# Four graph layers on eight cores: every engine's written-out order and all PSUM banks replaced by a newly planned set

## The chip, the cores and the metric

One Trainium2 chip, all 8 cores, one launch. Each core works on its own eighth of the batch; the cores exchange nothing. The metric is the device time in microseconds of the slowest core. Lower is better. A profiled execution lists a span for each core, which is the time from its first to its last instruction.

## The reference

The batch has 64 graphs of 128 nodes with 256 features each, and an adjacency matrix `adj` of 128 x 128 for each graph. Four layers follow each other, each with a residual and a layer norm with ReLU ahead:

```
h = relu(layernorm(x)); x = x + L0(h, adj)   # softmax-like: adj * exp(q k^T), rows normed, times value
h = relu(layernorm(x)); x = x + L1(h, adj)   # H = sum_k T^k h Wk[k] + bk[k], T = normed(adj * exp(leaky(si + sj)))
h = relu(layernorm(x)); x = x + L2(h, adj)   # softmax over columns where adj > 0.5, times h W, then ELU
h = relu(layernorm(x)); x = x + L3(h, adj)   # w = sum_m (q k^T * adj), softmax over nodes, times v
```

## The kernel before

A core has 8 graphs, held as 4 pairs (index `p`) of 2 graphs (index `j`). Work on a pair is a chain through five engines: GpSimd or VectorE norms the rows (`normed`), TensorE transposes them into a PSUM bank (`turn0` to `turn3`, one per layer), ScalarE writes the ReLU of it rounded to a short form (`hi`, into `h_hi`), VectorE the rest of the rounding (`lo`, into `h_lo`), and TensorE multiplies both parts with weights that are split in the same way (`w_hi`, `w_lo`). A product is therefore issued as a `_hi` part (operand high, with both weight parts) and a `_lo` part. Products of this kind are all recorded at line 68.

The steps named further on, with the engine and, where a row shows them, the line in the program before:

- TensorE, layer 0: `turn0`; `keyq` (query and key in one, 8 products high and 4 low); `val0` (value, 4 high and 2 low for each graph); `score0` (L1147); `mix0` (attention times value, L1153, 3 products for each graph). `attention1` (L1268) makes two weight columns.
- ScalarE: `upper_v0` (L658) rounds the first value weights as soon as their load lands; `exp0` (L682) is the exponential of the scores; `att0_up` (L686) the rounded attention.
- VectorE: `lower_v0` (L1668) is the rest of that rounding of the value weights, two operands in SBUF; `lower_hop10` (L1864) and `lower_hop2` (L1860) the same for layer 1; `penalty` (L1775); `stat0`, `aggr0` (L1695, L1699) mean and variance; `outv` (L1825) the last sums into the output.
- GpSimd: `mom0`, `negmean0`, `rstd0` (L425, L422, L429) finish the norm's numbers of a pair, `norm0_1` (L433) applies them to the second graph; `xb` (L438) adds the value bias into `x`; `att0` (L441) multiplies by the adjacency, `att0_rest` (L445) takes the rest of its rounding; `lower_wh` (L493) and `lower_vqk` (L496) are weight roundings for layers 2 and 3; `trans` (L465) scales layer 1's transition matrix, and `norm1` (L460) norms for layer 1.
- SyncE issues all loads in one order, then the stores. A load of `x` for each pair, the weights in three pieces, `adj` and its transpose for each pair.

No scheduler runs on the chip: each engine works through its own list in the order in which the program is written, with `wait_ge` on semaphores between engines. Those lists, and the table of PSUM banks at the head (lines 32 to 61), were written by a planner outside this program; when a bank is used again, the list has waits for the readers of what it held.

Of the kernel before, what the change touches and what calls it, by code (L numbers as in the profile page):

```python
# [31 lines left out]
WARM_BANK = 5  # L32
KQW_BANK = 1
SMALL0_BANK = 3
VBIAS_BANK = 7
COLS1_BANK = 6
COLS2_BANK = 0
TURN0_BANK = (0, 7, 7, 1)
TURN1_BANK = (0, 5, 0, 5)
TURN2_BANK = (2, 2, 3, 6)  # L40
TURN3_BANK = (0, 2, 3, None)
KEYQ_BANK = (2, 2, 6, 4)
SCORE0_BANK = (5, 2, 7, 5)
SJROW_BANK = (0, 0, 7, 2)
TRANST_BANK = (5, 3, 1, 7)
WH1ROW_BANK = (5, 6, 1, 5)
W3ROW_BANK = (2, 0, 0, None)
ADJK_BANK = (0, 3, 3, None)
MIX2_BANK = (2, 2, 3, 1)
VAL0_BANK = (0, 3, 5, 2)  # L50
MIX0_BANK = (2, 0, 6, 4)
HOP2_BANK = (3, 6, 3, 4)
HOP10_BANK = (1, 0, 6, 4)
WH_BANK = (3, 0, 6, 0)
VQK_BANK = (6, 4, 1, 3)
# [16 lines left out]
def graph_layers_kernel(nc: bass.Bass, x_in, adj_in, adjT_in, weights_in, setup_in, turned_in, hop_bias_in,  # L72
# [8 lines left out]
    with ExitStack() as ctx:  # L81
# [3 lines left out]
        def sem(name):  # L85
            return ctx.enter_context(nc.semaphore(name))
# [115 lines left out]
        s_pool_constants = sem("pool_constants")  # L202
        s_mom0 = sem("mom0")
# [3 lines left out]
        s_att0_rest = sem("att0_rest")  # L207
        s_mom1 = sem("mom1")
# [8 lines left out]
        s_out = sem("out")  # L217
        s_weights_upper = sem("weights_upper")
        s_hi0 = sem("hi0")
        s_keyq_out = sem("keyq_out")  # L220
# [51 lines left out]
        s_qk_lo = sem("qk_lo")  # L272
        s_adjkf = sem("adjkf")
# [32 lines left out]
        s_colrstd3 = sem("colrstd3")  # L306
# [7 lines left out]
        s_colrstd3f = sem("colrstd3f")  # L314
# [7 lines left out]
        def _(sync):  # L322
# [49 lines left out]
            sync.wait_ge(s_pool_constants, 4)  # L372
# [12 lines left out]
            sync.wait_ge(s_out, 1)  # L385
            do_store(0, 1)
            do_store(0, 0)
            sync.wait_ge(s_outv, 1)
            do_store(2, 0)
            sync.wait_ge(s_out, 2)  # L390
            do_store(1, 1)
            do_store(1, 0)
# [10 lines left out]
        def _(pool):  # L403
# [17 lines left out]
            def do_negmean0(p):  # L421
                last = pool.tensor_scalar(negmean0[:, p], moments0[:, p, :, 0], -1.0, 1.0, ALU.mult, ALU.mult)  # L422

# [24 lines left out]
            def do_negmean1(p):  # L448
                last = pool.tensor_scalar(negmean1[:, p], moments1[:, p, :, 0], -1.0, 1.0, ALU.mult, ALU.mult)

# [41 lines left out]
            def do_lower_wh():  # L492
                last = pool.tensor_tensor(w_lo[:, :, WH:WH + D], w_all[:, :, WH:WH + D], w_hi[:, :, WH:WH + D].bitcast(F32), ALU.subtract)  # L493

            def do_lower_vqk():
                last = pool.tensor_tensor(w_lo[:, :, VQK:W_COLS], w_all[:, :, VQK:W_COLS], w_hi[:, :, VQK:W_COLS].bitcast(F32), ALU.subtract)  # L496

            do_set_minus_half()
# [30 lines left out]
            do_mom0(2)
            pool.wait_ge(s_mom0, 4)  # L530
# [1746 lines left out]
```

## Time and profile before

| | us |
|---|---|
| median of 3 runs | 94.71 (94.4 to 94.8) |
| the profiled execution | 95.38 |
| its span, slowest core (core 3) | 93.6 |
| the spans of the other seven cores | 91.9 to 92.3 |
| core 3, busy: TensorE products / VectorE / ScalarE / GpSimd | 86.7 / 64.5 / 60.1 / 49.5 |

The profiled execution lies 0.67 us above the median of the timed runs. Its own time is 1.78 us above the span of its slowest core.

### The profile page before, as it was taken

The page shows a single profiled execution, that of the slowest core. Times are in us where ns is not written, and L with a number is a line of the kernel's source. Part 1 is how long each engine was busy: PE and PEld are TensorE (multiplying, and loading weights), DVE is VectorE, ACT ScalarE, POOL GpSimd, SP SyncE. Part 2 cuts the span into 40 slices and gives each one's busy share as a digit, 9 for nine tenths or more (in the row PEclk, how much of TensorE's full clock was granted, in tenths as well). Part 3 has the DMA queues.
Part 4 walks back from the last instruction along what each step waited for, and adds up shares of the span by engine and source line. Part 5 has one row for each costly group of instructions (what it writes and reads, how often), then busy time and mean ns, then how long its engine had stood idle before and what let it go on. Part 6 is the DMA issues. An engine that isn't in the chain of part 4 may idle for free.

```text
span 93.6 us, 1815 instructions; the slowest of 8 cores (91.9 to 93.6 us)
## 1 busy us (share of the span) xinstructions
PE 86.7 (93%) x602; PEld 79.4 (85%) x602; DVE 64.5 (69%) x239; ACT 60.1 (64%) x187; POOL 49.5 (53%) x92
## 2 busy tenths in 40 slices
PE   5989949999989999999999999999999999999940
PEld 4758939999879999988989998898998988999920
DVE  0424699599939869479681481667759669969890
ACT  5004504899795584655355958939999899894510
POOL 1081657889999987675921234080750734444400
PEclk9999999999999999999999999999999999999995
DMA  1969999981000000000000000000000000003044
GB/s 27 251 166 283 245 242 309 262 268 42 0 0 0 0 0 7 7 0 0 0 0 0 7 0 0 0 0 0 0 0 7 4 0 0 0 4 112 7 165 171
DMA packets 4294, 6.05 MB, mean 65 GB/s; under 512 B 438, under 2 KB 2748, under 8 KB 4284
## 3 DMA queue, kind: packets, MB, share of 16 engines
q1 hardware_dynamic: 4284, 5.92, 23.1%
q8 instruction: 5, 0.08, 0.4%
q14 instruction: 5, 0.04, 0.2%
HBM read 4.87 MB, written 1.05 MB: 63 GB/s over the span
## 4 chain that ended last, share of the span: by engine, by line
PE 70%; DMA 9%; POOL 5%; ACT 5%; DVE 5%; SPq 2%; issue 1%; DVEq 0%; POOLq 0%
PE psum L68 39%; DMA w_all<-weights_in 9%; PE psum L1093 6%; PE psum L1208 4%; PE psum L1153 3%; POOL att L441 3%; PE psum L1158 2%; DVE w_lo L1668 2%; PE psum L1147 2%; PE psum L1193 2%; PE psum L1213 2%; POOL x L438 1%; PE psum L1224 1%; POOL att_rest L445 1%; PE psum L1173 1%; ACT w_hi L791 1%
## 5 line engine op out<-in xcount | busy, mean ns | idle before, releaser
L68 PE MATMUL psum<-w_hi,h_hi 128*128 128x258 f32 (+4 forms) x84 | 26.2, 330 | 1.4 <-DVE w_lo L1668 1.4
L68 PE MATMUL psum<-w_lo,h_hi 128*128 128x258 f32 (+4 forms) x84 | 24.8, 312 | 0.0
L68 PE MATMUL psum<-w_hi,h_lo 128*128 128x258 f32 (+4 forms) x84 | 19.4, 326 | 0.0
L68 PEld LDWEIGHTS psum<-w_hi,h_hi 128*128 128x128 f32 x84 | 15.9, 189 | 2.4 <-DVE w_lo L1668 1.5
L68 PEld LDWEIGHTS psum<-w_lo,h_hi 128*128 128x128 f32 x84 | 15.9, 190 | 0.4
L68 PEld LDWEIGHTS psum<-w_hi,h_lo 128*128 128x128 f32 x84 | 12.7, 190 | 0.2
L662 ACT ACTIVATE h_hi<-psum 128x512 fp32r<-128x512 f32 x4 | 2.3, 596 | 9.4 <-PE psum L1126 9.4
L1099 PE MATMUL psum<-ones_r 128*128 128x512 f32 x16 | 6.7, 579 | 1.0 <-DVE ones_r L1652 1.0
L473 POOL TENSOR_TENSOR rstd<-squares,minus_half 128x2 f32<-128x2 f32 x4 | 2.8, 696 | 9.1 <-ACT y L722 9.1
L485 POOL TENSOR_SCALAR leaky<-leaky,suminv 128x128 f32<-128x128 f32 x8 | 3.2, 412 | 7.2 <-DVE suminv L1783 7.2
L1099 PEld LDWEIGHTS psum<-ones_r 128*128 128x128 f32 x16 | 4.6, 296 | 2.1 <-DVE ones_r L1652 1.0
L438 POOL TENSOR_TENSOR x<-x,value_bias 128x512 f32<-128x512 f32 x4 | 5.3, 1316 | 1.3 <-DVE normed L1703 1.3
L1093 PE MATMUL psum<-hop_upper,transT_upper 128*128 128x256 f32 x16 | 5.1, 316 | 0.0
L460 POOL TENSOR_SCALAR normed<-x,negmean,rstd 128x256 f32<-128x256 f32 x8 | 4.6, 579 | 0.4
L1758 DVE SCALAR_TENSOR_TENSOR x<-psum,x 128x256 f32<-128x256 f32 x8 | 3.1, 423 | 2.3 <-PE psum L1093 2.3
L1695 DVE BATCH_NORM_STATS2 stats<-x 128x6 f32<-128x256 f32 x8 | 2.9, 411 | 2.7 <-DMA x<-x_in 2.7
L1208 PE MATMUL psum<-h,leaky 128*128 128x256 f32 x16 | 4.7, 387 | 0.0
L742 ACT ACTIVATE h<-psum,rstd 128x256 f32<-128x256 f32 x8 | 3.8, 495 | 1.1 <-PE psum L68 1.1
L1093 PE MATMUL psum<-hop_upper,transT_rest 128*128 128x256 f32 x16 | 4.5, 281 | 0.0
L1093 PE MATMUL psum<-hop_rest,transT_upper 128*128 128x256 f32 x16 | 4.5, 280 | 0.0
L489 POOL TENSOR_TENSOR y<-y,x 128x512 f32<-128x512 f32 x2 | 2.4, 1184 | 3.9 <-ACT y L771 3.9
L68 PE MATMUL psum<-h_hi,w_hi 128*128 128x256 f32 x16 | 4.3, 306 | 0.1
(187 smaller groups left out, 269.9 us busy)
## 6 DMA issues: line engine op xcount, KB each, us to landing
x<-x_in SPq DMA_DIRECT2D x4, 256.0 KB, 7.1
y_out<-y SPq DMA_DIRECT2D x8, 128.0 KB, 1.9
w_all<-weights_in SPq DMA_DIRECT2D x1, 770.0 KB, 7.8
w_all<-weights_in SPq DMA_DIRECT2D x1, 642.0 KB, 8.8
w_setup<-setup_in SPq DMA_DIRECT2D x2, 262.5 KB, 4.4
adjT<-adjT_in SPq DMA_DIRECT2D x4, 128.0 KB, 7.7
w_turned<-turned_in SPq DMA_DIRECT2D x2, 256.0 KB, 6.5
adj<-adj_in SPq DMA_DIRECT2D x4, 128.0 KB, 8.0
```

Of the source, the lines that this page charges most:

```text
L68: last = pe.matmul(out, a, b, start=(start and n == 0), stop=(stop and n == len(steps) - 1), skip_group_check=seeded)
L438: last = pool.tensor_tensor(x[:, p], x[:, p], value_bias[:, 0:1, :].broadcast_to([P, G, D]), ALU.add)
L441: last = pool.tensor_tensor(att0[:, p], att0[:, p], adjT[:, p], ALU.mult)
L460: last = pool.tensor_scalar(normed[:, p, j, 0:D], x[:, p, j], negmean1[:, p, j:j + 1], rstd1[:, p, j:j + 1], ALU.add, ALU.mult)
L485: last = pool.tensor_scalar(att2[:, p, j], att2[:, p, j], suminv2[:, p, j:j + 1], 1.0, ALU.mult, ALU.mult)
L742: last = act.activation(wh_sb[:, p, j], wh(p)[:, j, 0:D], ACT.Identity, scale=rstd2[:, p, j:j + 1])
L1093: last = pe.matmul(out, a[:, p, j], b[:, p, j], start=False, stop=(a is transT_rest), skip_group_check=True)
L1099: last = pe.matmul(warm[:, :], ones_r[:, :], ones_r[:, 0:1].broadcast_to([P, 2 * D]), start=True, stop=True)
L1153: last = pe.matmul(mix0(p)[:, j, 0:D + 2], a[:, p, j], b[:, p, j], start=(b is val0_upper and a is att0_upper), stop=(a is att0_rest))
L1208: last = pe.matmul(mix2(p)[:, j], att2[:, p, j], wh_sb[:, p, j], start=True, stop=True)
L1695: last = vec.bn_stats(stats0[:, p, j], x[:, p, j])
L1758: last = vec.scalar_tensor_tensor(x[:, p, j], hop10(p)[:, j, D:2 * D], 0.0, x[:, p, j], ALU.max, ALU.add, accum_out=total2[:, p, j:j + 1])
```

## The change

The lists of all five engines and the table of banks are replaced. The work is the same: the same products, the same sizes, the same 16 warming products. Semaphores are added where a new neighbour needs one (`negmean0`, `negmean1`, `h0`, `weights_lower_late`, `v_lo`) and two are dropped. The core of the diff, where the functions themselves are untouched but for an added increment:

```diff
@@ GpSimd's list
+            do_zero_ident()
             do_set_minus_half()
-            do_zero_ident()
+            do_zero_hop_rows()
+            pool.wait_ge(s_pool_constants, 1)
+            do_set_ident()
             pool.wait_ge(s_aggr0, 2)
-            do_negmean0(0)
             do_mom0(0)
...
-            pool.wait_ge(s_weights_upper, 6)
-            do_lower_wh()
-            pool.wait_ge(s_weights_upper, 7)
-            do_lower_vqk()
...
@@ SyncE's list
-            sync.wait_ge(s_pool_constants, 4)
+            sync.wait_ge(s_pool_constants, 3)
             do_load_hops(0)
...
@@ the end of TensorE's list
             do_w3rowf(3, 0)
-            do_v_hi(3, 0)
+            pe.wait_ge(s_scaled3, 4)
             pe.wait_ge(s_w3f, 2)
             do_w3rowf(3, 1)
...
             do_sum3f(3, 1)
+            do_v_hi(3, 1)
+            do_v_lo(3, 1)
@@ the end of VectorE's list
             vec.wait_ge(s_soft3f, 2)
+            vec.wait_ge(s_v_lo, 2)
             do_outv(3, 1)
```

At the end, the last value product `v(3,1)` stands behind the two sums `sum3f` (L1262 before), where before both `v` came ahead of them, and VectorE's last `outv` waits for it.

Three places in the lists. First GpSimd in layer 0, from the norms of pairs 2 and 3 to `att0_rest` of pair 1; `x` is `xb`, `att0` the product with the adjacency, and each row is one instruction unless a count stands at its end. Before:

```order
L433 TENSOR_SCALAR normed<-x,negmean0,rstd0 128x256 x2
L438 TENSOR_TENSOR x<-x,value_bias 128x512
L441 TENSOR_TENSOR att0<-att0,adjT 128x256
L438 TENSOR_TENSOR x<-x,value_bias 128x512
L441 TENSOR_TENSOR att0<-att0,adjT 128x256
L445 TENSOR_TENSOR att0_rest<-att0,att0_upper 128x256 x2
L493 TENSOR_TENSOR w_lo<-w_all,w_hi 128x2x256
L496 TENSOR_TENSOR w_lo<-w_all,w_hi 128x2x384
```

The same place of the changed program:

```order
L437 TENSOR_SCALAR normed<-x,negmean0,rstd0 128x256
L445 TENSOR_TENSOR att0<-att0,adjT 128x256
L442 TENSOR_TENSOR x<-x,value_bias 128x512
L449 TENSOR_TENSOR att0_rest<-att0,att0_upper 128x256
L437 TENSOR_SCALAR normed<-x,negmean0,rstd0 128x256
L445 TENSOR_TENSOR att0<-att0,adjT 128x256
L442 TENSOR_TENSOR x<-x,value_bias 128x512
L449 TENSOR_TENSOR att0_rest<-att0,att0_upper 128x256
L442 TENSOR_TENSOR x<-x,value_bias 128x512
```

Before, all four `xb` stood ahead of the first `att0_rest`: these two, and two more (L438, a row with x2) ahead of the norms of pairs 2 and 3. Now one does, a second stands ahead of `att0_rest` of pair 1, and none among the norms. The two weight roundings left this place.

Second, where they went: GpSimd in layer 1 of the changed program, between the norms of pair 2, `trans` of pair 1 (`alpha`) and the norms of pair 3.

```order
L465 TENSOR_SCALAR normed<-x,negmean1,rstd1 128x256 x2
L502 TENSOR_TENSOR w_lo<-w_all,w_hi 128x2x384
L457 TENSOR_SCALAR vareps1<-moments1 128x2
L461 TENSOR_TENSOR rstd1<-vareps1,minus_half 128x2
L470 TENSOR_SCALAR alpha<-alpha,rowinv1 128x128
L453 TENSOR_SCALAR negmean1<-moments1 128x2
L470 TENSOR_SCALAR alpha<-alpha,rowinv1 128x128
L465 TENSOR_SCALAR normed<-x,negmean1,rstd1 128x256 x2
L474 TENSOR_SCALAR normed<-x,negtotal2 128x256 x2
L498 TENSOR_TENSOR w_lo<-w_all,w_hi 128x2x256
L470 TENSOR_SCALAR alpha<-alpha,rowinv1 128x128 x2
```

`lower_vqk` (L502) now stands ahead of pair 1's `trans` and pair 3's norms, `lower_wh` (L498) ahead of pair 2's `trans`.

Third, TensorE's first products of layer 0, right behind `keyq_hi` of pair 0, before (the first row is a small sum of biases, the `ident,normed` row is `turn0` of pair 1):

```order
L1116 MATMUL psum<-w_setup,ones_r 128x8
L68 MATMUL psum<-w_hi,h_hi 128x258
L68 MATMUL psum<-w_lo,h_hi 128x258
L68 MATMUL psum<-w_hi,h_hi 128x258
L68 MATMUL psum<-w_lo,h_hi 128x258
L1126 MATMUL psum<-ident,normed 128x128 x2
L68 MATMUL psum<-h_lo,w_hi 128x256 x4
```

and in the changed program:

```order
L1120 MATMUL psum<-w_setup,ones_r 128x8
L68 MATMUL psum<-h_lo,w_hi 128x256 x4
L68 MATMUL psum<-w_hi,h_hi 128x258
L68 MATMUL psum<-w_lo,h_hi 128x258
L68 MATMUL psum<-w_hi,h_hi 128x258
L68 MATMUL psum<-w_lo,h_hi 128x258
L1130 MATMUL psum<-ident,normed 128x128 x2
```

The four low products of `keyq` (`h_lo,w_hi`) moved ahead of the first value product, which is the one that waits for `lower_v0`.

## Rows read from the trace of the kernel before

**Rows 1.** Cores: us from first to last instruction, mean granted clock.
```profile
core 0: 92.3 us, clock 0.992
...
core 3: 93.6 us, clock 0.987
```

**Rows 2.** Busy us of core 0 in two windows: PE, PEld, DVE, ACT, POOL, clock, DMA.
```profile
26.00:60.00 34.00, 33.98 (x249) 31.44 (x248) 23.12 (x83) 22.38 (x68) 19.59 (x40) 1.00 0.01 1
60.00:88.00 28.00, 27.93 (x196) 25.54 (x195) 22.31 (x102) 23.32 (x90) 12.07 (x21) 1.00 0.04 14
```

**Rows 3.** TensorE's waits on core 0: us in total, times, longest.
```profile
PE psum L1153 <- POOL att_rest L445: 0.7, 1, 0.7
PE psum L1126 <- DVE normed L1703: 0.3, 1, 0.3
```

**Rows 4.** TensorE's waits on core 3, which also has the second of rows 3.
```profile
PE psum L68 <- DVE w_lo L1668: 1.4, 1, 1.4
...
PE psum L1153 <- POOL att_rest L445: 0.4, 1, 0.4
```

**Rows 5.** Core 3 in order of time: start us, us, engine, line.
```profile
11.66 1.82 DVE L1668 TENSOR_TENSOR w_lo<-w_all,w_hi 128x514 fp32r<-128x514 f32 x1 [0.55 <-ACT w_hi L658]
11.67 1.26 POOL L438 TENSOR_TENSOR x<-x,value_bias 128x512 f32<-128x512 f32 x1
...
13.54 0.39 PE L68 MATMUL psum<-w_hi,h_hi 128*128 128x258 f32 x1 [1.36 <-DVE w_lo L1668]
```

**Rows 6.** The same place on core 0.
```profile
10.87 0.69 DVE L1668 TENSOR_TENSOR w_lo<-w_all,w_hi 128x514 fp32r<-128x514 f32 x1
10.99 1.15 POOL L433 TENSOR_SCALAR normed<-x,negmean,rstd 128x256 f32<-128x256 f32 x1
```

**Rows 7.** GpSimd on core 0 at the first norm.
```profile
4.63 0.19 POOL L422 TENSOR_SCALAR negmean<-moments 128x2 f32<-128x2 f32 x1 [3.67 <-DVE moments L1699]
...
5.15 0.29 POOL L417 TENSOR_SCALAR_AFFINE_SELECT ident<-ident 128x128 f32<-128x128 f32 x1
```

**Rows 8.** GpSimd on core 0, 12 to 19 us.
```profile
12.12 2.53 POOL L438 TENSOR_TENSOR x<-x,value_bias 128x512 f32<-128x512 f32 x2
14.71 0.19 POOL L425 TENSOR_SCALAR vareps<-moments 128x2 f32<-128x2 f32 x1
...
17.15 1.13 POOL L433 TENSOR_SCALAR normed<-x,negmean,rstd 128x256 f32<-128x256 f32 x2
```

**Rows 9.** VectorE and GpSimd on core 0, 18 to 23 us.
```profile
18.34 1.21 DVE L1864 TENSOR_TENSOR w_lo<-w_all,w_hi 128x1024 fp32r<-128x1024 f32 x1
18.43 2.26 POOL L438 TENSOR_TENSOR x<-x,value_bias 128x512 f32<-128x512 f32 x1
...
22.56 0.69 DVE L1860 TENSOR_TENSOR w_lo<-w_all,w_hi 128x512 fp32r<-128x512 f32 x1
```

**Rows 10.** Chain that ended last on core 0: start us, us, engine, line.
```profile
20.65 0.79 POOL att L441
...
23.84 0.69 POOL att_rest L445
```

**Rows 11.** TensorE on core 0 at the first `mix0`.
```profile
24.58 0.39 PE L1153 MATMUL psum<-val_upper,att_upper 128*128 128x258 f32 x1 [0.69 <-POOL att_rest L445]
...
25.76 0.64 PE L68 MATMUL psum<-h_lo,w_hi 128*128 128x256 f32 x4
```

**Rows 12.** GpSimd on core 0 after the first `att0_rest`.
```profile
25.18 1.30 POOL L493 TENSOR_TENSOR w_lo<-w_all,w_hi 128x512 fp32r<-128x512 f32 x1
26.43 1.86 POOL L496 TENSOR_TENSOR w_lo<-w_all,w_hi 128x768 fp32r<-128x768 f32 x1
```

**Rows 13.** GpSimd's waits in layer 1, core 3.
```profile
POOL negmean L449 <- DVE moments L1729: 2.1, 2, 1.1
...
POOL alpha L465 <- DVE rowinv L1746: 1.9, 2, 1.5
```

**Rows 14.** The end of TensorE's and VectorE's work on core 3.
```profile
89.22 0.78 PE L1262 MATMUL psum<-expcol,ones_r 128*128 128x1 f32 x4
...
90.32 0.87 DVE L1825 SCALAR_TENSOR_TENSOR y<-psum,soft,x 128x256 f32<-128x256 f32 x2
```

More of the change, by code:

```diff
@@ L29 @@
 S_WK, S_WQ, S_BQ, S_A1, S_BK, S_BV1, S_A2, S_VB, S_TERMS, S_COLS = 0, 256, 512, 513, 515, 516, 518, 520, 521, 525
[L32 to L46, printed above, removed]
-W3ROW_BANK = (2, 0, 0, None)
[L48 to L55, printed above, removed]
+WARM_BANK = 7
+KQW_BANK = 0
+SMALL0_BANK = 5
+VBIAS_BANK = 4
+COLS1_BANK = 1
+COLS2_BANK = 4
+TURN0_BANK = (6, 6, 5, 0)
+TURN1_BANK = (0, 2, 5, 2)
+TURN2_BANK = (6, 3, 5, 0)
+TURN3_BANK = (2, 1, 3, None)
+KEYQ_BANK = (7, 0, 4, 5)
+SCORE0_BANK = (1, 7, 2, 6)
+SJROW_BANK = (4, 1, 3, 5)
+TRANST_BANK = (5, 4, 3, 0)
+WH1ROW_BANK = (0, 3, 1, 2)
+W3ROW_BANK = (2, 0, 0, None)
+ADJK_BANK = (2, 0, 3, None)
+MIX2_BANK = (1, 3, 3, 1)
+VAL0_BANK = (2, 2, 6, 3)
+MIX0_BANK = (2, 2, 5, 4)
+HOP2_BANK = (0, 6, 6, 4)
+HOP10_BANK = (2, 0, 6, 6)
+WH_BANK = (1, 4, 4, 1)
+VQK_BANK = (6, 4, 1, 6)
 QK_BANK = (None, None, None, 6)
@@ L202, in graph_layers_kernel @@
         s_pool_constants = sem("pool_constants")
+        s_negmean0 = sem("negmean0")
         s_mom0 = sem("mom0")
@@ L422, in do_negmean0 @@
                 last = pool.tensor_scalar(negmean0[:, p], moments0[:, p, :, 0], -1.0, 1.0, ALU.mult, ALU.mult)
+                last.then_inc(s_negmean0, 1)
             def do_mom0(p):
@@ L666, in do_h0 @@
                 last = act.activation(h0[:, p], turn0(p), ACT.Relu)
+                last.then_inc(s_h0, 1)
             def do_keyq_out(p):
@@ L1412, in _ @@
             do_hop10_lo(0, 0)
+            pe.wait_ge(s_load_wt[1], 16)
+            pe.wait_ge(s_x1, 8)
+            do_attention2()
+            pe.wait_ge(s_norm1, 5)
+            pe.wait_ge(s_transT_rest, 1)
+            do_turn1(2, 0)
+            do_hop1_t(0, 0)
+            pe.wait_ge(s_norm1, 6)
+            do_turn1(2, 1)
+            do_hop1_t(0, 1)
+            do_hop10_hi(1, 0)
+            pe.wait_ge(s_hop2_rest, 2)
             pe.wait_ge(s_hi1, 3)
+            do_hop2_hi(2, 0)
+            do_hop10_lo(1, 0)
@@ L1504, in _ @@
+            do_wh_lo(1, 1)
+            pe.wait_ge(s_att2, 1)
+            do_mix2(0, 0)
+            do_wh_lo(1, 0)
+            pe.wait_ge(s_hop1_rest, 3)
+            do_hop0_t(2, 0)
+            pe.wait_ge(s_att2, 2)
+            pe.wait_ge(s_wh_out, 2)
+            do_mix2(0, 1)
+            do_hop0_t(2, 1)
+            pe.wait_ge(s_trans, 7)
+            do_transT(3, 0)
+            pe.wait_ge(s_x2, 5)
+            do_hop10_hi(3, 0)
             pe.wait_ge(s_wh_cols, 3)
             do_wh1row(1, 0)
+            pe.wait_ge(s_wh_cols, 4)
@@ L2202, in _ @@
             do_soft3(1)
+            vec.wait_ge(s_expcol3, 3)
+            do_colrstd3(2)
             vec.wait_ge(s_adjkf, 1)
```

892 lines of the change are left out of this document (438 added, 454 removed).

## Prediction

> **What bounds the kernel now.** Read the cores first, then TensorE's busy time by window, then its waits, and last the rows on either side of each wait. Seven cores end between 91.9 and 92.3 us, and core 3 alone at 93.6 [rows 1]. On core 0, which stands for the seven, TensorE is busy 33.98 of the 34 us from 26 to 60, and 27.93 of the 28 us up to 88 [rows 2]. No other engine is full there: ScalarE has 23.32 of 28, VectorE 22.31. So from 26 us to its last stretch the program takes as long as TensorE's products take, and the change has the same products. What is left to win are TensorE's waits ahead of 26 us, and what lies behind its work at the end. On core 0 the waits are 0.3 and 0.7 us [rows 3], on core 3 they are 1.4 (1.36 in the row) and 0.4 [rows 4, 5] and the same 0.3, that is 1.0 and 2.1 us. The wait for the first constants, about 1 us on every core, stays.
>
> Does an early wait pass through to the end? Core 3 waits 1.1 us more than core 0 and ends 1.3 us later [rows 1, 3, 4]. It passes nearly whole, in either direction.
>
> **Core 3's wait for the value weights.** VectorE's `lower_v0` took 1.82 us there, and 0.69 on core 0 [rows 5, 6]. The difference, 1.13, is a GpSimd instruction: on core 3 `xb` was started at 11.67 and ran 1.26 us, and `lower_v0`, put down at 11.66, ended only some 0.55 us behind it. On core 0 `lower_v0` came first, and GpSimd's norm, started 0.12 us later, took 1.15. Which of the two goes first hangs on the landing of a load. In the new list GpSimd has no `xb` ahead of `att0` of pair 0, so behind its norm of pair 1 nothing stands there for `lower_v0` to meet. From 11.66 it is over at 11.66 + 0.69 = 12.35. TensorE was through with its earlier products at 13.54 - 1.36 = 12.18; it now has the four low `keyq` products there as well, about 4 x 0.13 = 0.5 us (nine products of such a size lie between 24.58 and 25.76, 0.13 each [rows 11]), and starts about 0.3 us earlier (next part): 12.4. The wait of 1.36 is gone and nothing takes its place. Bounds: 0 to 0.5 us left, if the load is as late again.
>
> **The first norm.** GpSimd ran `negmean0` and the selection for `ident` ahead of `rstd0` of pair 0. Their starts lie 0.26 us before the instructions that follow (4.63 to 4.89, by the second row 5.15 to 5.41), so 0.52 us of GpSimd's way leaves [rows 7]. TensorE waited 0.3 us there on both cores [rows 3], and gets no more than that: -0.3. The zeroing of `hop_rows` also goes ahead, which lets SyncE issue its later loads sooner; I cost this at nothing, since the loads that the early stages wait for stand ahead of it in the same list.
>
> **The wait at `mix0`.** On core 0 the wait of 0.69 is for `att0_rest` of pair 0, which ends a GpSimd chain [rows 10, 11]. Before it GpSimd has run all four `xb`; two of them take 2.53 us together, and the norms of pairs 2 and 3 start only when they are over, at 14.71 [rows 8]. Both are put behind. With one `xb` less again ahead of `att0_rest` of pair 0, that wait goes: -0.7 on core 0, -0.4 on core 3.
>
> The next thing late is `att0_rest` of pair 1, for which `mix0` of pair 1 waits. TensorE comes to it as follows: before, it was through at 24.58 - 0.69 = 23.89; the new list leaves out `keyq_hi(3)` (8 products), and has two `mix0` of pair 0 (6) and one and a half `val0` of pair 2 (8) more ahead of this point: +6 x 0.13 = 0.8, and -0.3 for the first norm, so about 24.3. GpSimd: its norm of pair 2 started at 17.15 and loses about 0.9 us of `xb` and of the wait behind it (14.71 against about 13.8), so 16.3; norm 0.56 (half of 1.13), then `att0` 0.79, `xb` 1.27, `att0_rest` 0.69, norm 0.56, and again 0.79, 1.27, 0.69 [rows 8, 10]: 6.6 us, to 22.9. But VectorE has `lower_hop10` and `lower_hop2` in the same stretch, 1.21 and 0.69 us [rows 9]; and one row shows what happens then: `xb` issued 0.09 us behind `lower_hop10` took 2.26 in place of 1.27, as if it stood still meanwhile. With both in full, 22.9 + 1.9 = 24.8. The new wait lies between 0 (none meets) and 0.9 (both meet, and `exp0` of pair 1 comes 0.4 late); I take 0.4 on core 0 and 0.2 on core 3, whose TensorE comes later by part of its late load.
>
> The Trainium skill, page SBUF — State Buffer, section "Who interferes with whom", states that VectorE with two operands in SBUF and a GpSimd instruction that reads SBUF exclude each other for the whole instruction, and that issue order decides who blocks. Rows 5, 6 and 9 agree with it in both directions (1.82 against 0.69; 2.26 against 1.27). It speaks against this change in one place, since by it both roundings would push GpSimd's chain to 24.8; if they ran side by side, the chain would be over at 22.9 and the sum would be 0.4 us lower.
>
> **Layer 1 and later.** `lower_wh` and `lower_vqk`, 1.30 and 1.86 us, ran in one block from 25.18 on [rows 12]; now they stand among the norms and `trans` of layer 1. GpSimd waited there up to 1.1 us before a norm and 1.5 before a `trans` [rows 13], 4.0 us in four waits, so that most of 3.16 us fits in. Behind them queue `rstd1` of pair 3 and `trans` of pairs 1 and 2, and behind these TensorE's `transT` and `turn1`. I take 0.2 us of new waits for this and all later reorderings together; bounds 0 (before there was 0.02 + 0.07 in two windows) and 1.6 (half of 3.16 uncovered).
>
> **The end.** `v(3,1)` moves behind `sum3f`, six products of 0.13: 0.8 us from about 89.6. The last `outv`, second of the two that start at 90.32 and take 0.87 together [rows 14], started near 90.75 before; now it waits for products that end near 90.8 with their latency: +0.1 (0 to 0.4). The order of the stores costs nothing, as the last one is the same.
>
> **Sum.** Core 3: 93.6 - 2.1 + 0.2 + 0.2 + 0.1 = 92.0. Core 0: 92.3 - 1.0 + 0.4 + 0.2 + 0.1 = 92.0. The profiled execution takes 1.78 us beyond its slowest core: 93.8. Against its own 95.38 that is -1.6; against the median of 94.71 it is -0.9, because in the timed runs the slowest core must have been nearer to the other seven (94.71 - 1.78 = 92.9). Predicted: **93.8 us**, 1.0% below the median. I take 0.5% (0.47 us) as the least difference that a measurement of this kernel tells from none.
>
> **Rivals.** *Nothing new waits.* Core 0 ends at 92.3 - 1.0 = 91.3, core 3 at 91.5, so 93.3. For it: not one wait from 26 us on in the old lists [rows 2]. Against it: `att0_rest` of pair 1. Chance 0.22.
>
> *The meeting moves.* Some core again has a VectorE rounding behind a GpSimd add on the way to TensorE, for instance `lower_hop2` ahead of `x1` of pair 0, or `lower_hop10` behind `xb` of pair 0. One such meeting costs 1.13 [rows 5, 6]: 92.0 + 1.1 + 1.78 = 94.9, no change that can be told. The change would then not do what it says. For it: new neighbours are there. Against it: on seven of eight cores the old meeting fell out well. Chance 0.25.
>
> *Slower.* `lower_vqk` stands in front of `rstd1(3)` and `trans` of pair 1. If GpSimd's spare time has gone, because TensorE and VectorE now come earlier with what it waits for, its 1.86 us and then the 1.30 of `lower_wh` go into `transT` and `turn1`. It decides from where more than 1.4 of the 3.16 us are uncovered (92.0 + 1.4 + 1.78 = 95.2, 0.5% above). With half of it, 1.6, the time is 95.4. For it: GpSimd is the engine that ended the waits ahead of 26 us. Against it: its 4.0 us of waits [rows 13]. Chance 0.13.
>
> **How the numbers follow.** The forecast, 93.4 to 94.5 with its own bounds, has 0.40. Faster by over 0.5% is below 94.24: three quarters of the forecast (0.30), the first rival (0.22), a little of the second (0.05): 0.57. Within 0.5%: a quarter of the forecast (0.10) and most of the second rival (0.18): 0.28. Slower: the third (0.13) and the rest of the second: 0.15. The range runs from 93.1, which is just below the first rival, to 95.2, where the slower case begins.
>
> **What would show it.** In the changed kernel `lower_v0` should take about 0.7 us on every core, the wait for `normed` at `turn0` be under 0.1, and core 3 no longer stand out. TensorE should have one wait of some tenths for `att0_rest`, at `mix0` of pair 1 and not of pair 0, and be busy 33.8 of 34 us from 26 to 60. The forecast is wrong if TensorE waits in total more than 1 us between 26 and 88, or if a wait for GpSimd's `alpha` or a norm of layer 1 appears; or if `lower_v0` meets the norm of pair 1 and is late again.

## The result, and the profile after

The changed kernel takes 93.41 us (median of 10 runs, 93.29 to 94.31), the kernel before on the same chip 94.62. The ratio is 0.989 (95% interval 0.986 to 0.992): 1.1% faster. Run once more, beside later experiments, it took 93.39, ratio 0.986 (0.982 to 0.990). Ratios leave out the executions that fell into a slower state; the medians are of all executions. The forecast was 93.8 with 93.1 to 95.2. The profiled execution took 93.32 us, 1.9 more than its longest span.

For the comparison every core's span is cut at four instructions that both kernels have: the start of the first `turn0` on TensorE; the start of TensorE's last `sum3`, the column sum of pairs 0 to 2; the end of VectorE's last `outv`; and the end of the span. The pieces are differences between rows of the trace. **T** is the second, **tail** the third.

| | before, us | after, us |
|---|---|---|
| first `turn0` starts | 6.53 to 6.90 | 6.06 to 6.75 |
| T | 78.5 to 78.8, core 3 80.05 | 77.1 to 77.8 |
| tail | 4.33 to 4.35 | 4.56 to 4.57 on four cores, 5.01 to 5.44 on the other four |
| last store, to the end of the span | 2.25 to 2.62 | 2.17 to 2.95 |

On core 0 this is 6.63 + 78.73 + 4.35 + 2.60 = 92.3 before and 6.31 + 77.55 + 4.57 + 2.95 = 91.4 after. The cores of the changed kernel, for [rows 1] (us, mean granted clock): core 3 has lost 2.3 us and no longer stands out.

```profile
core 0: 91.4 us, clock 0.997
...
core 3: 91.3 us, clock 0.974
...
core 6: 91.4 us, clock 0.974
```

Busy time of core 0 in the two windows of [rows 2] (TensorE, its weight loads, VectorE, ScalarE, GpSimd, clock, DMA). Nothing new waits in layer 1: TensorE has no gap. GpSimd is up from 19.59 to 22.73. The two weight roundings are 3.15 of that; 2.34 of them lay behind 26 us before as well. The rest is mainly an `xb` (1.29) and one more `rstd` of layer 2 (0.7), which came into this window.

```profile
26.00:60.00 34.00, 34.00 (x253) 32.09 (x252) 23.68 (x85) 22.20 (x69) 22.73 (x42) 1.00 0.01 1
60.00:88.00 28.00, 27.23 (x187) 24.96 (x185) 22.49 (x106) 23.24 (x88) 10.93 (x18) 1.00 0.06 20
```

TensorE's waits, for [rows 3, 4]. Core 0 has, beside that for the first constants, only two waits in the tail, as all cores have (what waits, for what: us, count, us of the longest):

```profile
PE psum L1263 <- DVE w_terms L1849: 0.3, 1, 0.3
PE psum L1267 <- ACT expcol L781: 0.3, 1, 0.3
```

Core 2 is the only one with a listed wait for `att0_rest`, and it is for pair 1 (L1157 is `mix0`). With cores 3 and 7 it also waits 0.2 to 0.5 us at the first `turn0` (L1130), where the prediction wanted under 0.1; core 6 waits 0.26 for `keyq_sb` at a score.

```profile
PE psum L1157 <- POOL att_rest L449: 0.3, 1, 0.3
PE psum L1130 <- DVE normed L1718: 0.2, 1, 0.2
```

For [rows 5], the same place on core 3 (start us, us, engine, line). Behind the norm of pair 1 GpSimd has nothing:

```profile
10.29 0.55 POOL L437 TENSOR_SCALAR normed<-x,negmean,rstd 128x256 f32<-128x256 f32 x1
```

and VectorE's `lower_v0` (L1683) takes 0.68 us there; on the eight cores it is 0.68 to 0.69.

```profile
10.91 0.68 DVE L1683 TENSOR_TENSOR w_lo<-w_all,w_hi 128x514 fp32r<-128x514 f32 x1
```

For [rows 8, 9, 10], GpSimd's chain on core 0 to `att0_rest` of pair 1:

```profile
16.94 0.73 POOL L445 TENSOR_TENSOR att<-att,adjT 128x256 f32<-128x256 f32 x1
17.63 1.28 POOL L442 TENSOR_TENSOR x<-x,value_bias 128x512 f32<-128x512 f32 x1
19.98 0.73 POOL L449 TENSOR_TENSOR att_rest<-att,att_upper 128x256 fp32r<-128x256 f32 x1 [1.07 <-ACT att_upper L684]
...
21.92 1.73 POOL L442 TENSOR_TENSOR x<-x,value_bias 128x512 f32<-128x512 f32 x1
23.61 0.74 POOL L449 TENSOR_TENSOR att_rest<-att,att_upper 128x256 fp32r<-128x256 f32 x1
```

VectorE's `lower_hop10` beside the first addition, and `lower_hop2` (L1873) beside the second:

```profile
17.90 2.10 DVE L1877 TENSOR_TENSOR w_lo<-w_all,w_hi 128x1024 fp32r<-128x1024 f32 x1 [1.20 <-ACT w_hi L789]
...
21.78 0.73 DVE L1873 TENSOR_TENSOR w_lo<-w_all,w_hi 128x512 fp32r<-128x512 f32 x1
```

And TensorE's first product of `mix0` of pair 1:

```profile
24.50 0.36 PE L1157 MATMUL psum<-val_upper,att_upper 128*128 128x258 f32 x1
```

`att0_rest` of pair 1 ends at 24.35, and `mix0` starts 0.15 behind that. On all eight cores the distance is 0.14 to 0.15, as in the run further on in which this wait is plainly listed ("with less between `mix0` of pair 0 and of pair 1"). So TensorE does wait for `att0_rest` of pair 1 on every core. Between the starts of the product before and of `mix0` lie 0.28 us on core 0 and 0.26 to 0.57 on the eight, where neighbours of this size stand 0.12 apart: the wait costs 0.16 on core 0 and 0.14 to 0.45 on the eight. Most of it is not listed, because the modelled end of the product before covers it, and it counts as busy.

The meeting that the prediction feared is there twice. `lower_hop10` took 1.29 to 2.37 us on the eight cores, 1.21 where it went first [rows 9]; no wait of TensorE for it is listed. `xb` of pair 1 takes 1.73 to 1.75 on every core in place of 1.28, beside `lower_hop2`, and these 0.45 us lie on the chain to `att0_rest` of pair 1. `att0` of pair 0 starts at 16.94; in [rows 10] at 20.65.

The tail, for [rows 14], on core 5: `sum3f` (L1267), the six products of `v(3,1)` (first and fifth row shown) and the last `outv`.

```profile
85.90 0.78 PE L1267 MATMUL psum<-expcol,ones_r 128*128 128x1 f32 x4 [0.29 <-ACT expcol L781]
86.54 0.36 PE L68 MATMUL psum<-w_hi,h_hi 128*128 128x256 f32 x1
...
87.10 0.39 PE L68 MATMUL psum<-w_hi,h_lo 128*128 128x256 f32 x2
...
87.60 0.48 DVE L1839 SCALAR_TENSOR_TENSOR y<-psum,soft,x 128x256 f32<-128x256 f32 x1 [0.27 <-PE psum L68]
```

The same on core 6:

```profile
86.22 0.98 PE L1267 MATMUL psum<-expcol,ones_r 128*128 128x1 f32 x4 [0.29 <-ACT expcol L781]
87.06 0.56 PE L68 MATMUL psum<-w_hi,h_hi 128*128 128x256 f32 x1
...
88.06 0.63 PE L68 MATMUL psum<-w_hi,h_lo 128*128 128x256 f32 x2
88.80 0.48 DVE L1839 SCALAR_TENSOR_TENSOR y<-psum,soft,x 128x256 f32<-128x256 f32 x1 [0.94 <-PE psum L68]
```

And the window of both, columns as above, core 5 first:

```profile
86.00:88.00 2.00, 1.48 (x10) 1.19 (x10) 1.73 (x10) 0.20 (x1) 0.00 (x0) 1.00 0.54 182
...
86.00:88.00 2.00, 1.77 (x8) 1.69 (x9) 1.64 (x10) 0.37 (x2) 0.00 (x0) 0.65 0.58 194
```

On core 5 the granted clock stays at 1.00, and the last `outv` waits 0.27 us for the moved products. On core 6 it falls to the lower level (0.5, that is 1.2 GHz) from 86.6 us on, the products stand 0.21 us apart in place of 0.12, and `outv` waits 0.94.

### The profile page after: what moved, and what is told of

Same layout as the page of the kernel before. It is cut to its first block, busy times and chain, and to the rows that moved or that the text cites. A ratio compares the mean times of both kernels' runs of the same rounds, so it can differ in the third digit from the quotient of the medians.

```text
span 91.4 us, 1823 instructions; the slowest of 8 cores (90.4 to 91.4 us)
## 1 busy us (share of the span) xinstructions
PE 86.6 (95%) x602; PEld 80.2 (88%) x602; DVE 62.8 (69%) x239; ACT 59.9 (66%) x187; POOL 48.5 (53%) x92
## 4 chain that ended last, share of the span: by engine, by line
PE 74%; DMA 11%; SPq 6%; ACT 3%; DVE 2%; issue 1%; DVEq 0%
PE psum L68 42%; DMA w_all<-weights_in 11%; PE psum L1097 6%; PE psum L1212 4%; PE psum L1157 4%; PE psum L1151 3%; PE psum L1162 2%; PE psum L1197 2%; SPq L327 2%; PE psum L1217 1%; PE psum L1228 1%; SPq L355 1%; ACT w_hi L789 1%; PE psum L1267 1%; PE psum L1182 1%; PE psum L1173 1%
## 5 line engine op out<-in xcount | busy, mean ns | idle before, releaser
L68 PE MATMUL psum<-w_hi,h_hi 128*128 128x258 f32 (+4 forms) x84 | 26.8, 335 | 0.0
L1103 PE MATMUL psum<-ones_r 128*128 128x512 f32 x16 | 5.9, 532 | 1.0 <-DVE ones_r L1667 1.0
L470 POOL TENSOR_SCALAR alpha<-alpha,rowinv 128x128 f32<-128x128 f32 x8 | 2.9, 370 | 3.8 <-DVE rowinv L1761 3.7
L429 POOL TENSOR_SCALAR vareps<-moments 128x2 f32<-128x2 f32 x4 | 0.8, 191 | 7.8 <-DVE moments L1714 7.7
L668 ACT ACTIVATE keyq_sb<-psum,vectors 128x256 f32<-128x256 f32 x8 | 3.3, 468 | 2.3 <-PE psum L68 2.3
L1773 DVE SCALAR_TENSOR_TENSOR x<-psum,x 128x256 f32<-128x256 f32 x8 | 3.2, 422 | 2.4 <-PE psum L1097 2.3
L651 ACT ACTIVATE w_hi<-psum 128x514 fp32r<-128x514 f32 x1 | 0.6, 600 | 6.5 <-PE psum L1108 6.5
L1802 DVE SCALAR_TENSOR_TENSOR x<-psum,x 128x256 f32<-128x256 f32 x8 | 3.4, 421 | 2.0 <-ACT normed L753 2.0
L1151 PE MATMUL psum<-h,keyq_sb 128*128 128x128 f32 x32 | 4.5, 278 | 0.3 <-ACT keyq_sb L668 0.3
```

What stands on the lines that cost most here:

```text
L68: last = pe.matmul(out, a, b, start=(start and n == 0), stop=(stop and n == len(steps) - 1), skip_group_check=seeded)
L668: last = act.activation(keyq_sb[:, p, m], keyq(p)[:, m], ACT.Identity, bias=vectors[:, m:m + 1])
L1103: last = pe.matmul(warm[:, :], ones_r[:, :], ones_r[:, 0:1].broadcast_to([P, 2 * D]), start=True, stop=True)
L1151: last = pe.matmul(score0(p)[:, j], keyq_sb[:, p, c, N * j:N * (j + 1)], h0[:, p, c, N * j:N * (j + 1)], start=(c == 0), stop=(c == C - 1))
L1773: last = vec.scalar_tensor_tensor(x[:, p, j], hop10(p)[:, j, D:2 * D], 0.0, x[:, p, j], ALU.max, ALU.add, accum_out=total2[:, p, j:j + 1])
L1802: last = vec.scalar_tensor_tensor(x[:, p, j], mix2(p)[:, j], 0.0, x[:, p, j], ALU.max, ALU.add)
```

## The experiments

The theory at this point: the order of GpSimd's list made the gain, the additions (`xb`) behind `att0` above all. The rival: an edit of one list does little, and TensorE's own new order made it. First a ladder from the kernel before upwards, then single parts of the changed kernel undone. Ratios are to the kernel before on the same chip. The diffs show the calls that moved; the waits and semaphores that go with them are left out.

**The additions alone, in the kernel before.**

```diff
-            do_xb(0)
-            do_xb(1)
...
-            do_xb(3)
             do_att0(0)
-            do_xb(2)
-            do_att0(1)
+            do_xb(0)
             do_att0_rest(0)
+            do_att0(1)
+            do_xb(1)
             do_att0_rest(1)
+            do_xb(2)
+            do_xb(3)
             do_lower_wh()
             do_lower_vqk()
```

> The kernel before with one edit: GpSimd's four bias additions (xb) leave the norms of layer 0 and go behind att0 of pairs 0 and 1 and behind att0_rest of pair 1, all else as before. T is the time from TensorE's first turn0 to its last sum of layer 3's columns (sum3), 78.5 to 78.8 us on seven cores before, 77.1 to 77.8 in the changed kernel. Theory (the order of GpSimd's list ahead of att0_rest made most of the gain): TensorE's wait of 0.7 us at mix0 of pair 0 goes, a wait of 0 to 0.4 for att0_rest of pair 1 may follow it, T is 77.9 to 78.2, no core has a lower_v0 over 0.8 us, and the time is 93.9 to 94.2. Rival (the order and neighbours of TensorE's own products made the gain): in TensorE's old order mix0 of pair 1 stands right behind that of pair 0, so the 0.7 us move there whole, T stays at 78.5 to 78.8 and the time at 94.5 to 94.7.

98.68 us, ratio 1.043 (1.040 to 1.046): 4% slower, which neither theory had. Its core 5, TensorE's waits (in brackets; L1150 is `mix0`, L1155 `turn1`):

```profile
26.16 0.39 PE L1150 MATMUL psum<-val_upper,att_upper 128*128 128x258 f32 x1 [1.49 <-POOL att_rest L445]
...
33.54 0.44 PE L1155 MATMUL psum<-ident,normed 128*128 128x128 f32 x2 [1.74 <-POOL normed L460]
```

GpSimd on the same core:

```profile
19.73 0.73 POOL L441 TENSOR_TENSOR att<-att,adjT 128x256 f32<-128x256 f32 x1 [1.94 <-ACT att L679]
...
28.57 1.27 POOL L493 TENSOR_TENSOR w_lo<-w_all,w_hi 128x512 fp32r<-128x512 f32 x1
29.80 1.82 POOL L496 TENSOR_TENSOR w_lo<-w_all,w_hi 128x768 fp32r<-128x768 f32 x1
```

The wait of 0.7 at `mix0` of pair 0 is gone on every core, as the theory said, but it moved to pair 1, as the rival said, and grew to 1.49. `att0` of pair 0 starts at 19.73, 1.07 earlier than in the kernel before on this core. What keeps it from starting earlier stands in GpSimd's first row: the engine now has nothing to do for 1.94 us, until ScalarE's `exp0` of pair 0 (`att`). The additions had filled that time for nothing; behind `att0` they are late by as much, and push the two weight roundings into the norms of layer 1, where TensorE waits 1.74 more. T is 81.6 on this core, and 82.3 to 83.1 on the others. These differ in the clock behind the long wait. The window 36 to 40 us on core 0:

```profile
36.00:40.00 4.00, 4.00 (x26) 4.00 (x26) 3.16 (x10) 1.37 (x4) 2.79 (x5) 0.71 0.03 8
```

and on core 5:

```profile
36.00:40.00 4.00, 4.00 (x32) 3.76 (x31) 3.93 (x12) 1.94 (x6) 2.84 (x6) 1.00 0.03 8
```

**And GpSimd's head.**

```diff
+            do_zero_hop_rows()
+            do_set_ident()
             pool.wait_ge(s_aggr0, 2)
-            do_negmean0(0)
             do_mom0(0)
-            do_set_ident()
             do_rstd0(0)
+            do_negmean0(0)
             do_norm0_1(0)
-            do_zero_hop_rows()
```

> The one before and a second edit: GpSimd selects ident and zeroes hop_rows before it waits for the first moments, and negmean0 stands behind rstd0. Theory: the first turn0 starts at 6.1 to 6.4 us where it started at 6.5 to 6.9, T is that of the run with the additions alone, the time 0.3 us below it (93.6 to 93.9). Rival: the warming products ahead of turn0 end late enough on the slowest core to take the gain back, the time is within 0.1 us of the run with the additions alone.

99.07 us, ratio 1.048 (1.045 to 1.052). The first `turn0` starts at 6.4 to 6.6 (6.6 to 7.1 in the run ahead), so that step works. The time doesn't show it: T is 81.8 to 83.3, and which cores fall in clock differs from run to run by more than 0.3 us.

**And the weight roundings in layer 1.**

```diff
-            do_lower_wh()
-            do_lower_vqk()
...
             do_norm1(2, 1)
             do_trans(0, 0)
             do_trans(0, 1)
+            do_lower_vqk()
...
             do_norm2p(0, 1)
+            do_lower_wh()
```

> The two before and a third edit: lower_vqk goes behind the norms of pair 2 in layer 1 and lower_wh behind the first norms of layer 2, as in the changed kernel. Theory: both lie in GpSimd's waits, T changes by less than 0.1 us, or falls by up to 0.2 as the first trans comes earlier; no wait of TensorE for alpha or a norm over 0.2 us. Rival (the slower case of the prediction): over half of the 3.16 us is uncovered, T grows by 0.5 to 1.6 us and TensorE waits at turn1, transT or turn2.

95.61 us, ratio 1.011 (1.008 to 1.014): 3.5 us back. T is 80.1 to 80.5. The wait at `turn1` is gone and no clock fell behind it. What is left on core 0:

```profile
PE psum L1154 <- POOL att_rest L448: 1.5, 1, 1.5
...
PE psum L1094 <- DVE transT_rest L1752: 0.7, 1, 0.7
```

The theory had T within 0.2 us and no wait over 0.2. T fell by about 2 us, and the second of these waits is 0.7: `lower_vqk` meets VectorE's masking of `alpha` in layer 1 (rows of the next run, below), which holds up `transT_rest`.

**And the scores of pair 0 earlier.** The trace of the changed kernel suggests what was missing: its `exp0` of pair 0 starts at 15.1 us, where the kernel before has 18.9.

```diff
 TensorE
+            do_score0(0, 0)
+            do_score0(0, 1)
             do_keyq_hi(1)
             do_keyq_lo(1)
             do_val0_hi(1, 1)
-            do_score0(0, 0)
-            do_score0(0, 1)
 ScalarE
             do_kbias(0)
+            do_exp0(0, 0)
+            do_exp0(0, 1)
             do_upper_hop10()
             do_keyq_out(1)
             do_upper_hop2()
-            do_exp0(0, 0)
-            do_exp0(0, 1)
             do_hi0(2)
+            do_att0_up(0)
             do_hi0(3)
...
             do_exp0(1, 1)
-            do_att0_up(0)
```

> The kernel before with four edits: the three of the run with additions, head and weights (95.6 us, T 80.1 to 80.5, a wait of 1.5 us for att0_rest of pair 1), and the scores of pair 0 earlier, as in the changed kernel: TensorE has score0 of pair 0 ahead of keyq_hi of pair 1, and ScalarE has exp0 of pair 0 ahead of upper_hop10, and att0_up of pair 0 ahead of the second hi0. Theory (new: what makes room for the additions is that exp0 of pair 0, 18.9 us before and 15.1 in the changed kernel, releases GpSimd's chain earlier): att0 of pair 0 starts at 17.5 to 18.5 instead of 19.7, the wait of 1.5 us falls to 0 to 0.4, T is 78.4 to 79.0, the time 94.0 to 94.5. Rival (the chain is limited by GpSimd's own work, the additions among it, and exp0 is covered): the wait stays over 1 us and the time above 95.2.

95.55 us, ratio 1.009 (1.006 to 1.012): no better than the run ahead. The first half of the theory held. `att0` starts at 17.52 and the wait for `att0_rest` is 0.5 in place of 1.5. The second half fell. GpSimd on core 0:

```profile
17.52 0.74 POOL L444 TENSOR_TENSOR att<-att,adjT 128x256 f32<-128x256 f32 x1
18.23 1.33 POOL L441 TENSOR_TENSOR x<-x,value_bias 128x512 f32<-128x512 f32 x1
...
40.92 1.87 POOL L500 TENSOR_TENSOR w_lo<-w_all,w_hi 128x768 fp32r<-128x768 f32 x1
```

VectorE beside it:

```profile
18.35 2.29 DVE L1867 TENSOR_TENSOR w_lo<-w_all,w_hi 128x1024 fp32r<-128x1024 f32 x1
...
41.43 1.51 DVE L1744 CUSTOM_DVE_ANT_0 alpha<-leaky,adj 128x128 f32<-128x128 f32 x1
```

And TensorE's waits:

```profile
PE psum L1094 <- DVE transT_rest L1753: 0.7, 1, 0.7
...
PE psum L1154 <- POOL att_rest L448: 0.5, 1, 0.5
PE psum L68 <- DVE val_rest L1715: 0.5, 1, 0.5
```

The earlier addition now meets `lower_hop10`, 2.29 us, and in VectorE's old list `val_rest` of pair 1 is queued behind it: a new wait of 0.5. In the changed kernel the same meeting is there and its list has room behind it. This is the rival "the meeting moves", on a list that wasn't made for it.

**The changed kernel with two additions back ahead of the norms.**

```diff
             do_norm0_1(1)
+            do_xb(0)
+            do_xb(1)
             do_mom0(3)
...
             do_att0(0)
-            do_xb(0)
...
             do_att0(1)
-            do_xb(1)
```

> The changed kernel with xb of pairs 0 and 1 put back behind the norm of pair 1, ahead of the norms of pairs 2 and 3. Theory: the norm of pair 2 comes some 1.7 to 2.5 us later (15.4 in the changed kernel), TensorE waits 0.4 to 0.8 us at turn0 of pair 2 and not at mix0, T grows by about 0.5, the time to 93.8 to 94.1. Rival (the place of the additions is worth nothing in the new lists): GpSimd's own wait of 1.9 us for ScalarE's att0_up ahead of the first att0_rest takes it up, T stays at 77.1 to 77.8 and the time at 93.3 to 93.5.

Ratio 1.044 (1.040 to 1.047), 98.97 us: the theory's side, with a price far above it. On core 4, VectorE:

```profile
18.06 0.41 DVE L1721 TENSOR_SCALAR normed<-x,moments,rstd 128x256 f32<-128x256 f32 x1 [3.09 <-POOL rstd L433]
...
18.59 0.68 DVE L1730 TENSOR_TENSOR val_rest<-psum,val_upper 128x512 fp32r<-128x512 f32 x1
```

and TensorE behind it:

```profile
19.33 0.39 PE L68 MATMUL psum<-w_hi,h_hi 128*128 128x258 f32 x1 [2.22 <-DVE val_rest L1730]
21.42 0.65 PE L1133 MATMUL psum<-ident,normed 128*128 128x128 f32 x2 [0.89 <-POOL normed L437]
```

Not only the norm of pair 2 is late, but also `rstd0` of pair 3, for which VectorE's norm waits 3.09 us, and `val_rest` of pair 0 stands behind that norm in VectorE's list. So the additions do have to be behind, in these lists.

**The changed kernel with `exp0` of pair 0 late.**

```diff
-            do_exp0(0, 1)
-            do_exp0(0, 0)
             do_h0(1)
             do_upper_hop10()
             do_upper_hop2()
+            do_exp0(0, 1)
+            do_exp0(0, 0)
             do_keyq_out(1)
```

> The changed kernel with one edit on ScalarE: exp0 of pair 0 stands behind upper_hop10 and upper_hop2, for whose weights a load lands near 16.7 us. Theory (as in the run beside it): exp0 ends at 19 where it ended at 15.7, GpSimd's att0 of pair 0 starts near 19.2 instead of 16, both att0_rest come 2 to 3 us later, TensorE waits 2 to 3 us in total for att0_rest, and with what a lower clock behind such a wait takes the time is 95.5 to 97.5. Rival (in the changed kernel GpSimd waits 1.9 us for att0_up in any case, so exp0 has that much room): the wait is under 1 us and the time under 94.4.

Ratio 1.034 (1.028 to 1.041), 98.49 us. The order of two instructions on ScalarE is worth more than the whole gain. The place was another than expected. No core lists a wait for `att0_rest`; TensorE stops for 1.5 to 2.6 us at `attention1`, whose bank held the scores that `exp0` reads (core 0):

```profile
18.66 1.84 PE L1273 MATMUL psum<-w_setup,w_turned 128*128 128x2 f32 x8 [2.17 <-ACT att L680]
```

**The changed kernel with less between `mix0` of pair 0 and of pair 1.**

```diff
-            do_val0_lo(2, 1)
-            do_val0_hi(2, 0)
-            do_val0_lo(2, 0)
             do_mix0(1, 0)
             do_mix0(1, 1)
+            do_val0_lo(2, 1)
+            do_val0_hi(2, 0)
+            do_val0_lo(2, 0)
```

> The changed kernel with one edit on TensorE: eight of the products of val0 of pair 2 that stand between mix0 of pair 0 and mix0 of pair 1 go behind the latter. Theory (the new neighbours on TensorE are what covers att0_rest of pair 1): mix0 of pair 1 waits 0.7 to 1.2 us, T is 78.0 to 78.5, the time 94.1 to 94.6, the gain of the change nearly gone. Rival (att0_rest of pair 1 has room, since seven of eight cores showed no wait): under 0.3 us of wait and 93.3 to 93.6.

94.55 us, ratio 0.999 (0.997 to 1.002): the gain is gone, as the theory said. The wait was sized 0.7 to 1.2 and is 0.9 to 1.5 on the eight cores. The wait for `att0_rest` of pair 1 (L1157) on core 0:

```profile
PE psum L1157 <- POOL att_rest L449: 1.5, 1, 1.5
```

Eight products of 0.12 us taken away give about that much wait on seven cores, and more on core 0: the cover had nothing to spare.

**The changed kernel with the old head.**

```diff
-            do_set_ident()
             pool.wait_ge(s_aggr0, 2)
+            do_negmean0(0)
             do_mom0(0)
+            do_set_ident()
             do_rstd0(0)
-            do_negmean0(0)
             do_norm0_1(0)
```

> The changed kernel with GpSimd's old head: negmean0 and the selection of ident ahead of rstd0 of pair 0. Theory: turn0 starts 0.3 us later on cores where the warming products end early (6.4 to 6.7 where the changed kernel has 6.1 to 6.4), the time is 0.2 to 0.4 us above the changed kernel. Rival (the warming products, not the norm, set the start): same time within 0.1 us.

93.65 us, against 93.39 for the changed kernel on the same chip: 0.26 more, of the size expected, and the intervals of the two ratios overlap (0.985 to 0.993 and 0.982 to 0.990). The first `turn0` starts at 6.4 to 7.2; in the changed kernel beside it at 6.1 to 6.6.

**The tail.** The changed kernel again, then with `v(3,1)` ahead of `sum3f`, then split, twice.

> The changed kernel once more, on the chip of the runs beside it. Expected 93.3 to 93.6 us. From TensorE's last sum of pairs 0 to 2 to the end of the last outv (the tail), the changed kernel took 4.56 us on cores with the full clock to the end and 5.0 to 5.4 on four cores whose granted clock fell to 0.5 from about 86.5 us on; the kernel before took 4.34 on every core. Theory: which cores fall changes from run to run, that some fall does not. Rival: it was one disturbed execution, and here the tail is 4.56 on all cores.

93.39 us. Tail 4.56 to 4.57 on four cores, 5.05 to 5.31 on the other four, and not the same four: the theory's side.

```diff
             do_v_hi(3, 0)
             do_v_lo(3, 0)
+            do_v_hi(3, 1)
+            do_v_lo(3, 1)
             do_sum3f(3, 0)
             do_sum3f(3, 1)
-            do_v_hi(3, 1)
-            do_v_lo(3, 1)
```

> The changed kernel with one part undone: v(3,1) stands ahead of sum3f again. Theory of the lower clock (six products at half the pace, ahead of the last outv, cost up to 0.9 us): the products now run ahead of the wait for expcol, where the clock is still full; the tail is 4.4 to 4.6 on every core, no core 5.0 or more, and the time 92.8 to 93.1. Rival (the products fill the gap ahead of sum3f and push it back: twelve of them take 1.6 us from 85.0 on, and sum3f stood at 86.2): sum3f starts 0.3 to 0.4 us later, the tail is 4.6 to 4.9 everywhere and the time 93.2 to 93.5.

Ratio 0.995 (0.991 to 0.999), against 0.986 beside it: 0.9% slower than the changed kernel. The tail is 4.41 to 4.43 on seven cores, and 5.80 on core 0, where the clock fell earlier:

```profile
86.63 0.41 PE L68 MATMUL psum<-w_hi,h_hi 128*128 128x256 f32 x1
...
87.91 0.85 PE L1267 MATMUL psum<-expcol,ones_r 128*128 128x1 f32 x4
```

There all twelve products run at half the pace ahead of `sum3f`, which, counted from `sum3`, starts 1.1 us later than on the other cores. On core 4 the last store took 4.86 us and ended that execution; why, these runs don't tell. That the whole 0.9% comes from the clock is therefore not shown. The theory's 92.8 to 93.1 and the rival's 93.2 to 93.5 both missed.

```diff
             do_v_lo(3, 0)
+            do_v_hi(3, 1)
             do_sum3f(3, 0)
             do_sum3f(3, 1)
-            do_v_hi(3, 1)
             do_v_lo(3, 1)
```

> The changed kernel with v(3,1) split: its four high products ahead of sum3f, in the gap in which TensorE waits for expcol, and its two low ones behind. Theory: sum3f starts no later than in the changed kernel (within 0.1 us), the last outv waits for VectorE's own chain and no more for the products, the tail is 4.3 to 4.4 at full clock and under 4.8 at half, the time 92.7 to 93.1, below both kernels. Rival (the end is set by the store, 2.2 to 2.9 us behind the last outv, which differs more from core to core than the tail): the tail falls as said and the time stays within 0.2 us of the changed kernel.

93.68 us, ratio 0.988 (0.983 to 0.993). The tail is 4.33 to 4.34 on all eight cores, as expected, and the time isn't better.

> The run with v(3,1) split, once more, since its six times lay between 93.0 and 95.05 us. If the tail of 4.33 us on every core is worth its 0.2 to 1.1 us, the median is 92.8 to 93.1; if other differences between cores (the first turn0 at 6.0 to 7.2 us, the last store 2.2 to 3.0 us) set the slowest core, it is 93.3 to 93.7, that of the changed kernel.

93.85 us, ratio 0.989 (0.986 to 0.993); the tail 4.33 on seven cores and 5.39 on one. In the profiled execution the slowest core was core 0, whose load of `x` for pair 1 was late: VectorE's statistics waited for it, and `lower_kq` stands behind them.

```profile
10.08 0.75 DVE L1710 BATCH_NORM_STATS2 stats<-x 128x6 f32<-128x256 f32 x2 [3.87 <-DMA x<-x_in]
```

TensorE then waits for `lower_kq`:

```profile
11.78 0.36 PE L68 MATMUL psum<-h_hi,w_hi 128*128 128x256 f32 x1 [1.14 <-DVE w_lo L1679]
```

So 0.2 to 1.0 us less tail is no gain in the time, and another late core is only one reason. The typical core did gain: the median of all cores' spans is 90.8 and 90.6 us in the two runs, 91.1 and 91.0 in the two of the changed kernel. But part of the time lies outside the spans. In the executions that the ratios use, the time exceeds the longest span by 1.7 to 1.9 us throughout for the kernel before and the changed one, and by up to 2.6 and 3.3 in these two runs: one execution of 93.86 us has no span over 90.6. What adds this, no run shows. No version was found that beats the changed kernel.

## Why the prediction was right, and where it was not

The time is 0.4 us below the forecast and inside the range; the rival "nothing new waits", 93.3, is nearer to it than the forecast. That it came so close is in part luck: several terms missed in opposite directions, as follows.

- *Core 3's wait for `lower_v0`*: right in place and size. It takes 0.68 to 0.69 on every core, and nothing took its place. It had moved only the one profiled execution, as said.
- *The first norm*, -0.3: `turn0` starts 0.32 earlier on core 0. Undoing it costs 0.26, which the two intervals don't tell from none.
- *The wait at `mix0`*, -0.7: it went. The new wait at `mix0` of pair 1, sized 0.4 on core 0, is there on every core, 0.16 on core 0 and up to 0.45. Both ends of the estimate were good (GpSimd's chain to 24.35 in a range of 22.9 to 24.8, one meeting of 0.45 in it; TensorE there at 24.3 as forecast), and the run with less cover shows how narrow that is.
- The step that failed in its reason is the price of "one `xb` less": the sum books -0.7 as if that move earned it by itself. Moving the additions alone did take away the wait for pair 0, and the kernel got 4.3% slower, as a longer wait for pair 1 and a late layer 1 took its place. In the kernel before, the additions held `att0` of pair 0 by 1.1 us at most (`exp0` ends at 19.51, `att0` starts at 20.65 on core 0). That it starts 3.7 us earlier in the changed kernel takes `exp0` of pair 0 at 15.1 in place of 18.9, by new orders on TensorE and ScalarE, and the additions behind it. The prediction never named this. Late `exp0` costs the changed kernel 4.9% (1.034 against 0.986), though by another way, the stop at `attention1` and the clock behind it. That these orders are enough for the gain is not shown: built up from the kernel before, they came to 95.55.
- *Layer 1*, +0.2: 0 on every core (34.00 of 34). The case "slower" was real as a danger, not as an outcome: in the kernel before with the roundings moved, `lower_vqk` did meet work on TensorE's way (0.7 us). In the changed kernel VectorE's `alpha` came 2 us behind its start, and was through in 0.28.
- *The end*, +0.1 (0 to 0.4): mis-sized. It is +0.22 with the full clock and +0.7 to +1.1 where the clock falls.
- What the sum lacked: T fell by 1.17 on core 0, of which the listed wait is 0.69. The other 0.48 lies almost wholly in what the view counts as busy: of T, TensorE is busy 78.02 us before and 77.55 after, for the same 568 products and at a clock of 1.00 both times. On the other seven cores the busy time of T is 0.3 to 0.9 us less. Gaps too short to be listed sum to 0.02 before and 0.00 after on core 0, so they are not it. "The change has the same products" is true, and from start to start they don't take the same time. What shortens them was not tried, so some 0.5 us of the gain stays open.

By the pieces of the table core 0 is 92.31 - 0.32 - 0.69 - 0.48 + 0.22 + 0.35 (a longer last store) = 91.39, for the 91.38 of the trace. Against the forecast's 92.0, the new wait, layer 1 and the busy time made it about 1.1 shorter, the end and the last store about 0.5 longer.

## What to carry to other kernels

Where every engine has a written-out list, a move on one list has no price of its own: the four additions moved behind `att0` by themselves make the kernel before 4.3% slower, and two of them put back ahead of the norms make the changed kernel 5.5% slower (1.044 against 0.989). Look first for what releases the chain (here one exponential), then for what may stand in front of it and behind. And cut each core's span into a few pieces between instructions that both kernels have: it showed what the busy shares and waits did not, time saved within TensorE's busy time, a tail that grew, and that a better tail of every core need not shorten the time.

## What the runs showed of the hardware

The granted clock falls behind a wait of TensorE on some cores and not on others. With `exp0` late, every core stopped at `attention1`, and the clock fell behind it on six of the eight. Core 0 and core 7 both stopped near 16 us (busy 0.48 and 0.20 of 2 us); from 20 to 22 us core 0 shows:

```profile
20.00:22.00 2.00, 2.00 (x10) 2.00 (x10) 0.00 (x0) 0.00 (x0) 0.61 (x1) 0.50 0.43 156
```

and core 7:

```profile
20.00:22.00 2.00, 2.00 (x20) 2.00 (x19) 0.00 (x0) 1.03 (x4) 0.66 (x2) 1.00 0.30 104
```

At 0.50 TensorE got through 10 products where core 7 had 20, and T is 82.96 against 79.78, with the stop on both. The Trainium skill, page TensorE: Matmul & The Clock Gate, section "HAM oscillation — how this bites in real kernels", tells of a kernel whose TensorE waits for loads between bursts of products, longer than this stop, and starts every burst at the lower clock. Core 0 went on at the lower clock too (0.50), core 7 did not (1.00): here such a stop is a risk on each core. In the tail of the changed kernel two waits of only 0.30 us came before such a fall on four cores, and the other four had the same two waits and no fall ahead of the last `outv`.

VectorE's smallest instructions are held up by GpSimd too. On core 6 of the changed kernel the first `shift` of the tail, 128x1, took 0.65 us beside GpSimd's last sum of 1.09, the second 0.16:

```profile
85.28 0.65 DVE L1858 TENSOR_TENSOR shift<-w,negmax 128x1 f32<-128x1 f32 x1
...
86.17 0.16 DVE L1858 TENSOR_TENSOR shift<-w,negmax 128x1 f32<-128x1 f32 x1
```

`outv`, with one operand in PSUM, took 0.48 beside the same sum as elsewhere. The Trainium skill, page SBUF — State Buffer, section "Who interferes with whom", states that a VectorE instruction with two operands in SBUF contends with a GpSimd instruction that reads SBUF. These rows agree with it, down to an operand of 128x1.
